# High parts of the level values rounded on ScalarE, and fifteen DMAs straight into the argument table

## What was changed

The high part's rounding to float16 moves from DVE to ACT, which does it after the second group of exponentials of a round; DVE waits for it and makes the low part only. Both walk through `p2` copy by copy now, where the inner step was over the copies before. The two tables in DRAM and the four DMAs of a round through them are gone. In their place come 15 DMAs from on-chip rows to on-chip rows, all issued by SP: three for the parts of G, six for the high parts (after ACT), and six for the low parts (after DVE). All of them come after the wait for `arg_full`, which stood between the writes to DRAM and the reads before.

```diff
+        def owned(p):
+            whole = p2[:].rearrange("v q p t -> v (q p t)")
+            step = NPL * TP + 1
+            rows = whole[:, p * TP:p * TP + (TW - 1) * step + TP - TW + 1]
+            return bass.AP(rows.tensor, rows.offset, [rows.ap[0], [step, TW], [TW, TA]])
+
+        by_q = lnlam[:].rearrange("v (a q) -> v q a", q=TW)
...
-        VROWS = 32
+        VROWS = 16 * (NPL * TW + NPG)
...
             def value_rows(c):
-                sp.wait_ge(part_step, NSTEP * c + 2)
-                sp.dma_start(v_dram.rearrange("q p v t -> v (q p) t"), p2[:].rearrange("v q p t -> v (q p) t")).then_inc(vsent, 16)
-                sp.wait_ge(gpart_step, NGS * c + NGS)
-                sp.dma_start(g_dram.rearrange("p h t -> h p t"), pg[GP:ZR]).then_inc(vsent, 16)
                 if not (isinstance(c, int) and c == 0):
                     sp.wait_ge(arg_full, 3 * c)
-                sp.wait_ge(vsent, 32 * c + 32)
-                sp.dma_start(val[0:VR].rearrange("r h t -> r (h t)"),
-                             v_dram.rearrange("q p (l h) t -> (q p l) (h t)", h=H)).then_inc(vrows, 16)
-                sp.dma_start(val[VR:GR, :, 0:T], g_dram).then_inc(vrows, 16)
+                sp.wait_ge(gpart_step, NGS * c + NGS)
+                for p in range(NPG):
+                    sp.dma_start(val[VR + p:VR + p + 1, :, 0:T], pg[GP:ZR, p, :]).then_inc(vrows, 16)
+                for p in range(NPL):
+                    if p == 0:
+                        sp.wait_ge(vhigh_done, c + 1)
+                    else:
+                        sp.wait_ge(part_step, c + 1)
+                    for q in range(TW):
+                        at = (q * NPL + p) * LV
+                        sp.dma_start(val[at:at + LV].rearrange("l h t -> l (h t)"), p2[:, q, p, :]).then_inc(vrows, 16)
...
+            def value_high(c):
+                act.wait_ge(lnlam_done, c + 1)
+                if not (isinstance(c, int) and c == 0):
+                    act.wait_ge(vrows, VROWS * c)
+                nc.scalar.copy(owned(0), by_q).then_inc(vhigh_done, 1)
...
                 exps(b, k, 1, first)
+                if one:
+                    value_high(c)
                 u_out(b, 3)
                 exps(b, k, 2, first)
...
             def parts(c, first=False):
-                by_q = lnlam[:].rearrange("v (a q) -> v a q", q=TW)
-                dve.wait_ge(lnlam_done, c + 1)
+                dve.wait_ge(vhigh_done, c + 1)
                 if not first:
-                    dve.wait_ge(vsent, 32 * c)
-                nc.vector.tensor_copy(owned(0), by_q).then_inc(part_step, 1)
-                dve.wait_ge(part_step, NSTEP * c + 1)
+                    dve.wait_ge(vrows, VROWS * c)
                 nc.vector.tensor_tensor(owned(1), by_q, owned(0), ALU.subtract).then_inc(part_step, 1)
```

More of the change, by code:

```diff
@@ L39 @@
 NPL, NPG = 2, 3
-NSTEP, NGS = 2, 5
+NGS = 5
 VR = TW * NPL * LV
@@ L323, in build @@
         scan_done = sem("scan_done")
+        vhigh_done = sem("vhigh_done")
         part_step = sem("part_step")
         gpart_step = sem("gpart_step")
-        vsent = sem("vsent")
         vrows = sem("vrows")
@@ L361, in build @@
         rows_dram = nc.dram_tensor("rows_by_slot", (ST * P, XW), F32, kind="Internal").ap()
-        v_dram = nc.dram_tensor("values_by_level", (TW, NPL, VC, TP), F16, kind="Internal").ap()
-        g_dram = nc.dram_tensor("gates_by_part", (NPG, H, T), F16, kind="Internal").ap()
         y_dram = nc.dram_tensor("y_by_slot", (ST * P, D), F32, kind="Internal").ap()
@@ L780, in loglam @@
                 if not (isinstance(c, int) and c == 0):
-                    act.wait_ge(part_step, NSTEP * c)
+                    act.wait_ge(part_step, c)
                 nc.scalar.activation(lnlam[:, 0:T], zz[0:VC, :], ACT.Ln, bias=consts[0:VC, 2:3]).then_inc(lnlam_done, 1)
+            def value_high(c):
[3 more added lines that the diff above has]
+                nc.scalar.copy(owned(0), by_q).then_inc(vhigh_done, 1)
             def z_out(b, part):
@@ L868, in _ @@
             loglam(0)
+            value_high(0)
             turned_out(3)
@@ L1226, in gate_parts @@
                 if not (isinstance(c, int) and c == 0):
-                    pool.wait_ge(vsent, 32 * c)
+                    pool.wait_ge(vrows, VROWS * c)
                 g, rest = gsum[GP:ZR, :], grest[GP:ZR, :]
```

## The program it belongs to

```python
g = -softplus(x @ Wg.T + bg);  G = cumsum(g, axis=1)
lam = softplus(dl + Lparam)                      # one value per head and level
A = scores * exp(G[t] - G[s]) * lam[level(t, s)] # s <= t, level = floor(log2(t - s)) + 1
y = A @ v
```

## Where the time went without the edit

| | |
|---|---|
| median of 3 runs | 898.41 us (898.03 to 900.17) |
| the profiled execution's own time | 893.26 us |
| its span | 891.5 us |
| PE busy | 791.3 us (89%) |
| DVE busy | 646.8 us (73%) |
| ACT busy | 496.8 us (56%) |
| POOL busy | 401.0 us (45%) |
| granted TensorE clock, mean | 0.946 |

### One profiled run, no edit

One profiled execution on the slowest core, in us unless ns is written; L12 is line 12 of the kernel. 1 busy time (PEld: TensorE's weight loads), 2 busy tenths in 40 slices (PEclk: granted clock), 3 DMA queues, 4 the chain that ended last, 5 costly groups with the idle time before them and its releaser, 6 DMA issues.

```text
span 891.5 us, 24467 instructions
## 1 busy us (share of the span) xinstructions
PE 791.3 (89%) x7081; PEld 719.3 (81%) x7083; DVE 646.8 (73%) x1298; ACT 496.8 (56%) x1509; POOL 401.0 (45%) x582
## 2 busy tenths in 40 slices
PE   2875699999999999997999999999989999999983
PEld 2865588888888888887999999888878888888873
DVE  8768787888787878883555555687877888888762
ACT  2332465666665666663555555765656666655651
POOL 0015445666545666640000000265566777667655
PEclk9555799999999999998999999999999999999997
DMA  9951023222222222232222222023233222333331
GB/s 287 336 126 43 24 66 91 72 71 71 72 79 87 75 68 71 69 85 82 63 63 60 63 63 57 23 82 86 82 106 88 82 82 76 97 100 87 90 87 36
DMA packets 99540, 76.86 MB, mean 86 GB/s; under 512 B 9144, under 2 KB 91053, under 8 KB 99251
## 3 DMA queue, kind: packets, MB, share of 16 engines
q1 hardware_dynamic: 95411, 67.91, 27.0%
q0 software_dynamic: 4096, 8.53, 3.0%
HBM read 41.55 MB, written 34.86 MB: 86 GB/s over the span
## 4 chain that ended last, share of the span: by engine, by line
PE 38%; DMA 26%; DVE 19%; ACT 8%; issue 5%; SPq 3%; DVEq 1%; POOL 0%; ACTq 0%; POOLq 0%
DMA gates_by_part<-pg 13%; DMA val<-gates_by_part 12%; PE arg L677 8%; DVE p L992 7%; ACT expo L795 6%; PE arg L598 5%; DVE p L990 4%; PE acc L687 4%; PE misc L687 3%; DVE att L1007 3%; PE sc L497 2%; PE misc L497 2%; PE acc L530 2%; PE misc L498 2%; PE misc L499 2%
## 5 line engine op out<-in xcount | busy, mean ns | idle before, releaser
L795 ACT ACTIVATE expo<-arg,negG 128x128 f32<-128x128 f32 x768 | 209.1, 384 | 156.1 <-PE arg L598 153.2
L624 PE MATMUL acc<-u,att 128*128 128x128 f32 x1536 | 189.5, 277 | 0.0
L624 PEld LDWEIGHTS acc<-u,att 128*128 128x128 f32 x1536 | 179.4, 192 | 0.1
L1007 DVE TENSOR_TENSOR att<-sc,expo 128x512 f32<-128x512 f32 x192 | 123.5, 684 | 14.7 <-ACT expo L795 11.6
L840 ACT ACTIVATE att<-arg,b1t 128x128 f32<-128x128 f32 x288 | 82.3, 368 | 81.2 <-PE arg L677 81.2
L1217 POOL COPY xnb<-xn_all 128x256 f32 (+1 forms) x32 | 13.0, 406 | 225.0 <-DMA y_by_slot<-got 172.1
L598 PEld LDWEIGHTS arg<-val,level 117*128 117x128 f16 x2144 | 63.8, 96 | 60.8 <-issue 44.2
L598 PE MATMUL arg<-val,level 117*128 117x48 f16 (+2 forms) x2144 | 71.2, 186 | 46.1 <-DMA val<-gates_by_part 35.8
L742 ACT CAST z_p<-misc 128x512 fp32r<-128x512 f32 x128 | 75.1, 587 | 56.9 <-PE misc L499 48.8
L950 DVE TENSOR_TENSOR z_p<-misc,z_p 128x512 fp32r<-128x512 f32 x128 | 85.4, 687 | 18.0 <-ACT z_p L742 17.2
L1230 POOL TENSOR_TENSOR pg<-gsum,consts 8x256 f16<-8x256 f32 x32 | 19.6, 612 | 174.1 <-DVE gsum L975 171.9
(11 more groups left out here) (151 smaller groups left out, 1680.4 us busy)
## 6 DMA issues: line engine op xcount, KB each, us to landing
values_by_level<-p SPq DMA_DIRECT2D x32, 435.4 KB
val<-values_by_level SPq DMA_DIRECT2D x32, 435.4 KB
rows_by_slot<-rowst SPq DMA_DIRECT2D x1, 4752.0 KB, 29.2
expo<-rows_by_slot SPq DMA_DIRECT2D x72, 66.0 KB, 1.8
y_by_slot<-got SPq DMA_DIRECT2D x72, 64.0 KB, 1.5
wstage<-in_w SPq DMA_DIRECT2D x2, 2048.0 KB, 10.1
out<-base SPq DMA_DIRECT2D x32, 128.0 KB, 2.5
w<-in_w SPq DMA_DIRECT2D x1, 2048.0 KB, 8.1
```

What stands on the lines that cost most here:

```text
L624: mm = nc.tensor.matmul(acc[:, qt, :], att[:, n, h, :], u[:, ks, h * D:(h + 1) * D], start=(h == 0 and n < 2), stop=(h == H - 1 and n != 1))
L795: ins = nc.scalar.activation(expo[:, m, h, :].rearrange("p (a c) -> p a c", a=2), arg[:, :, h, :], ACT.Exp, bias=negG[:, k, ks, h:h + 1])
L1007: nc.vector.tensor_tensor(att[:, n, 4 * half:4 * half + 4, :], sc[:, half], expo[:, m, 4 * half:4 * half + 4, :], ALU.mult).then_inc(mult_ ...
```

## Expected

PE was taken to bound the rounds, waiting about 1.15 us in each of 31 for the table; 36 us gained at best, less 6 us for late landings and ACT's delay, gave 898.4 - 30 = 868 us, range 856 to 892 us.

## Measured

The kernel now needs 13.4% more time.

| | before | after |
|---|---|---|
| median | 899.29 us (898.03 to 900.26, 4 runs) | 1019.53 us (1018.27 to 1022.73, 4 runs) |
| ratio | | 1.1343, 95% interval 1.1311 to 1.1375 |
| span of the profiled execution | 891.5 us | 1020.9 us |
| PE busy | 791.3 us | 843.3 us |
| span without PE busy | 100.2 us | 177.6 us |

The kernel became slower by 120 us, about 3.9 us in each of 31 rounds. The span grew by 129.4 us: 77.4 us in which PE was not busy, and 52.0 us in which it was busy longer with the same work.

A forecast was written before the change was run, and what follows sets the result against it.

The forecast's parts named there:

- The step that failed: SP's issuing each round: two issues took 0.94 us, so one takes some 0.47 us and fifteen take 7.1 us.
- the forecast's own sum: Table's completion in a round: issuing ends at 247.6 us, table complete near 250.1 us against 251.44 us, 1.3 us earlier.
- the landing: After SP's issuing ends, the DMAs land in the table in about 2.5 us, like that of the stores.
- The start: SP can start issuing once the third argument product ends, at 240.56 us; the low part is ready long before.
- The reading of the bound: In the rounds PE binds and waits for the table, about 1.15 us in each of 31; at best 36 us back.
- ACT's cast: ACT's added copy costs about 1 us a round, mostly within its 0.86 us wait before the third group of exponentials.
- The danger: Fifteen small DMAs on one queue cost 0.25 us more each: 973 us, half the excess about 915 us; slower by over 0.3%: 0.13.

## Review

### Why the prediction was wrong

The main cause of the measured 1019.53 us, against 899.29 us before, is that SP issues all fifteen new DMAs of a round one after the other, at 0.66 us for each of three and 0.77 us for each of twelve, with short gaps, and that all of it comes after the product that frees the table. In one round of the trace the last issue begins 11.3 us after that product and lands 2.5 us from there, and PE, which starts the round with this table, waits 3.7 us a round on average where it had waited 1.2 us. These waits sum to 109.8 us against 35.8 us before, and the lower clock behind them adds 52.0 us to PE's work: together 126.0 of the 129.4 us by which the profiled span grew. With six of the same fifteen DMAs issued by POOL beside SP, all data kept, the kernel took 864.12 us. With a sixteenth of the bytes in each value DMA and the same issues it still took 1008.31 us.

The forecast took its price of an issue from stores to DRAM. The profile of before had two rows of DMAs into the table itself (line, count, min/median/max of one issue in ns):

```profile
L432 SPq DMA_DIRECT2D val<-values_by_level x32: 303/306/310, 82.9 to 857.2; - x32
L434 SPq DMA_DIRECT2D val<-gates_by_part x32: 703/744/875, 83.3 to 857.6; - x32
```

- **Forecast: 868 us, with a range of 856 to 892 us, and 0.80 for faster.** Measured: slower by a factor of 1.134 (1.131 to 1.138). Direction and size were both wrong.
- **The step that failed: one issue of SP taken at 0.47 us, from two stores to DRAM.** Fifteen were put at 7.1 us; they took 11.9 us in one round of the trace, gaps included. The stores were the wrong rows to take it from: they go from 128 on-chip rows to DRAM, the new DMAs from 72 rows (or 8) into nine rows of an on-chip table (or one). With six of the DMAs aimed at DRAM from the same rows, one issue took 0.37 us; into the table it took 0.78 us in the same run. A nearer row was in the profile of before: the DMA that wrote the gate rows of the table, in 24 pieces, took 0.70 to 0.88 us to issue. By its median of 0.74 us the forecast's own sum is 15 x 0.74 + 2.5 = 13.6 us from the third argument product to the complete table, where the forecast had 9.6 us and the old way had 10.9 us; the measured one is 13.8 us. That the two agree so closely is partly luck, since an issue of 0.74 us with its gap left out is too short and the landing counted from the end of the last issue is too long.
- **The start was right, and the landing nearly so.** SP did begin as soon as the third argument product was done, and SP's issuing, not DVE's low part, did set the end. The last landing was taken at 2.5 us; it was 2.48 us, though counted from the beginning of the last issue and not from its end, so the forecast's sum had some 0.8 us too much here.
- **The reading of the bound was right.** In the rounds PE was said to be the limit and to wait only for this table; 74.0 us of the 77.4 us by which PE's time outside work grew are this wait. That a shorter path could give back the wait and no more, 36 us, was a little low: with the old route and ACT's cast the kernel fell by 45.5 us, and in the profiles 35.2 us of that lie outside PE's work and 6.8 us in it.
- **The danger was named and priced too low in chance.** The way to a slower time was fifteen issues that cost 0.25 us more each. They cost 0.32 us more on average (11.9 / 15 = 0.79 against 0.47 us). The forecast gave all slower ends 0.13, for a quantity on which the sum had only 1.3 us of room in a round. A margin of 1.3 us over fifteen issues is 0.09 us an issue, and the two rows of issues into the table already differed by 0.44 us. The 973 us that the forecast gave for this way also left out the clock.
- **What the forecast didn't have: the clock.** Of the added 129.4 us of span, 52.0 us are PE's own work taking longer. After a wait of 3.6 us PE had 0.52 of the full clock for the next 5.4 us in one round. The clock was lower behind 27 of 30 such waits, against 2 of 30 in the kernel before, with its shorter waits. With the value DMAs cut to one head, and waits of 2.2 us a round, it was lower behind 5 of 30, and PE's busy time was 793.9 us, practically that of before (791.3 us).
- **ACT's cast was taken at about 1 us and as nearly harmless.** It took 1.11 us. But the worth of this half of the change was taken too low, since it was counted only as part of a chain whose end the issues would set. With the old route through DRAM put back, and ACT's cast and the new walk through the parts kept, the kernel took 851.65 us, a ratio of 0.949 (0.944 to 0.954) to the kernel before: DVE's cast of 1.31 us before the first of the two trips through DRAM is gone from the chain, its low part is down from 1.64 to 1.04 us in the median, and this ends PE's old wait of 1.2 us a round. The cast and the walk were not tried apart. The change joined a good half with a bad one.

The Trainium skill, in "Trainium Kernel Development and Optimization", section "Key Constraints", says that issuing DMAs from several engines at once saves only the sequencer's issue time. The runs agree that it saves this time, and here this time was what PE waited for: moving six issues to POOL took PE's wait from 109.8 to 10.1 us and the kernel from 1019.53 to 864.12 us. In "Perfetto Trace Analysis", section "What "DMA-bound" means", the Trainium skill says of a DMA sequencer that is full of DMA slices that large descriptors are what matter. Here the number of DMAs, their target and a second queue mattered more: sixteen times smaller pieces left an issue at 0.774 us, an eighth as many pieces of the same size took it to 0.70 us, and the old route wrote 108 rows of the table in one issue of 0.31 us. No run kept the fifteen DMAs and made their pieces larger.

### What to carry to other kernels

Many small DMAs behind one wait are a serial program on the queue that issues them: count them, times the issue time of a DMA of the same kind (source, target and shape), plus one landing, and compare that with the two long trips they replace. Two trips through DRAM with two DMAs each can be shorter than one direct trip with fifteen. When such DMAs are needed, divide them between queues, and put them in the second queue where the engine isn't made to wait ahead of work that others need. And when a change has two halves, sum each by itself: here one was worth 45 us, and the other cost more than 160 us.

### What the runs showed of the hardware

- The issue time of a DMA on SP hardly depends on its bytes (0.774 us with 516 or with 32 bytes in a piece), somewhat on the number and shape of the pieces (0.70 us with 9, from nine rows to nine, and 0.77 us with 72, from 72 rows to nine), and strongly on the target: 0.37 us to DRAM and 0.78 us into nine rows of an on-chip table, from the same rows. What sets it on the table's side stays open.
- POOL issued such a DMA in 0.56 us at the median, and SP in 0.77 us in the same run.
- The longer PE's wait in a round, the more often it had a lower clock in the 5 us behind it: 27 of 30 rounds with waits of 3.7 us on average (the changed kernel), 26 of 30 with 3.0 us (a sixteenth of the bytes), 5 of 30 with 2.2 us (one head of eight), 2 of 30 with 1.2 us (the kernel before). For the same instructions PE was busy for 843.3, 847.9, 793.9 and 791.3 us.
- On DVE the walk through the parts copy by copy was cheaper than the old one, which had the copies inside: DVE's low part took 1.05 us instead of 1.64 us in the medians, and 1.02 us instead of 1.33 us in the shortest ones. ACT did the cast in 1.11 us that had taken DVE 1.31 us; the two engines were not compared on the same walk.
